# Attention outputs scaled after one permuting product, and an inverse Fourier sum taken as separate products

**Profile.** One profiled execution on the slowest core, in us unless ns is written; L12 is line 12 of the kernel. 1 busy time (PEld: TensorE's weight loads), 2 busy tenths in 40 slices (PEclk: granted clock), 3 DMA queues, 4 the chain that ended last, 5 costly groups with the idle time before them and its releaser, 6 DMA issues.

```text
span 114.5 us, 2814 instructions; the slowest of 8 cores (113.5 to 114.5 us)
## 1 busy us (share of the span) xinstructions
PE 102.6 (90%) x1078; PEld 83.3 (73%) x1078; DVE 57.2 (50%) x167; ACT 67.9 (59%) x170; POOL 39.8 (35%) x77
## 2 busy tenths in 40 slices
PE   6879997999999899998799988999989999998770
PEld 4657885886877677896687777796857789986660
DVE  5597777875611280025354879761118401147462
ACT  3768689796796453447486259969646341055710
POOL 7687999500057365003079990000003000000000
PEclk9999999999999999999999999999999999999999
DMA  3822557812999999300035784000000000000002
GB/s 81 155 69 75 175 167 201 205 31 24 140 328 344 321 337 347 157 0 0 0 96 183 192 226 105 0 0 0 6 0 0 0 6 0 0 3 0 6 0 69
DMA packets 6643, 11.59 MB, mean 101 GB/s; under 512 B 1462, under 2 KB 4990, under 8 KB 6502
## 3 DMA queue, kind: packets, MB, share of 16 engines
q1 hardware_dynamic: 5264, 8.76, 26.9%
q0 software_dynamic: 1280, 2.53, 8.0%
q10 hardware_dynamic: 86, 0.12, 0.4%
HBM read 6.65 MB, written 0.20 MB: 60 GB/s over the span
## 4 chain that ended last, share of the span: by engine, by line
PE 75%; DVE 11%; ACT 6%; issue 3%; DMA 3%; POOL 0%; POOLq 0%; DVEq 0%; ACTq 0%
PE bank L1077 9%; PE bank L1010 8%; PE bank L1085 7%; PE bank L1027 6%; PE bank L983 5%; PE bank L944 5%; DVE neg_max L517 4%; PE bank L980 3%; PE bank L955 3%; PE bank L924 3%; DMA x<-in_x 3%; PE bank L1066 3%; PE bank L1098 3%; PE bank L1041 2%; PE bank L1216 2%
## 5 line engine op out<-in xcount | busy, mean ns | idle before, releaser
L517 DVE TENSOR_REDUCE neg_max<-bank 98x2 f32<-98x392 f32 (+1 forms) x36 | 20.4, 603 | 6.5 <-PE bank L983 4.9
L742 ACT ACTIVATE PT<-bank 98x392 f32<-98x392 f32 (+1 forms) x30 | 14.5, 510 | 3.3 <-PE bank L1010 2.8
L388 POOL TENSOR_TENSOR rstd<-veps,half_pow 128x1 f32<-128x1 f32 x8 | 4.4, 555 | 30.5 <-DVE veps L472 30.4
L1010 PE MATMUL bank<-q_aug,k_aug 127*98 127x196 f32 (+1 forms) x96 | 14.5, 270 | 0.0
L1010 PEld LDWEIGHTS bank<-q_aug,k_aug 127*98 127x98 f32 (+1 forms) x96 | 11.7, 178 | 0.8 <-ACT PT L742 0.6
L1077 PE MATMUL bank<-yT,w_up 128*128 128x256 f32 (+1 forms) x48 | 10.9, 381 | 0.5 <-DVE yT L533 0.5
L983 PE MATMUL bank<-k_aug,q_aug 127*98 127x196 f32 x48 | 9.0, 285 | 1.8 <-DVE neg_max L517 1.2
L1077 PEld LDWEIGHTS bank<-yT,w_up 128*128 128x128 f32 (+1 forms) x48 | 8.9, 189 | 2.2 <-DVE yT L533 1.0
L983 PEld LDWEIGHTS bank<-k_aug,q_aug 127*98 127x98 f32 x48 | 5.8, 164 | 4.5 <-DVE neg_max L517 3.1
L770 ACT ACTIVATE hidden<-bank 128x256 f32<-128x256 f32 x12 | 4.6, 383 | 7.3 <-PE bank L1077 7.3
L733 ACT ACTIVATE q_aug<-bank 4x784 fp32r<-4x784 f32 (+1 forms) x12 | 7.0, 582 | 2.0 <-PE bank L992 1.9
(11 more groups left out here) (124 smaller groups left out, 198.4 us busy)
## 6 DMA issues: line engine op xcount, KB each, us to landing
w_up<-in_w_up SPq DMA_DIRECT2D x2, 768.0 KB, 10.0
w_down<-in_w_down SPq DMA_DIRECT2D x2, 576.0 KB, 11.3
w_mix<-in_w_mix SPq DMA_DIRECT2D x1, 1032.0 KB, 16.6
k_aug<-st POOLq DMA_DIRECT2D x16, 64.0 KB, 2.4
q_aug<-st SPq DMA_DIRECT2D x12, 64.0 KB, 2.5
q_aug<-st POOLq DMA_DIRECT2D x12, 64.0 KB, 2.3
q_aug<-st_r SPq DMA_DIRECT2D x12, 56.0 KB
q_aug<-st_r POOLq DMA_DIRECT2D x12, 56.0 KB, 2.5
```

Of the source, the lines that this page charges most:

```text
L517: v.tensor_reduce(dst, src.rearrange("p (r m) -> p r m", r=2), AX.X, ALU.max, negate=True).then_inc(S["max"], 1)
L742: s.activation(PT[0:rows, p % PT_SLOTS, 0:m], bank[P2_BANK[p % 3]][0:rows, 0:m], ACT.Exp).then_inc(S["exp"], 1)
L1010: last = t_.matmul(b[0:keys, at:at + m], of(k_aug, j)[0:ROWS, e, c + keys * k:c + keys * k + keys], of(q_aug, j)[0:ROWS, e, c:c + m], star ...
```

**Starting point.**

| what | before |
|---|---|
| median of 3 runs | 117.08 us (116.35 to 117.35) |
| the profiled execution | 116.35 us, span 114.5 us on the slowest core |
| spans of the 8 cores | 113.5 to 114.5 us |
| granted TensorE clock | 0.997 to 1.000 |
| TensorE (PE) busy | 102.6 us, 90% |
| weight loads (PEld) busy | 83.3 us |
| VectorE (DVE) busy | 57.2 us, 50% |
| ScalarE (ACT) busy | 67.9 us, 59% |
| chain that ended last | PE 75%, DVE 11%, ACT 6%, issue 3%, DMA 3% |

**Task.**

```python
attn = softmax(q * scale @ k.T + rel_h + rel_w)       # per head
out = attn @ v                                        # (196, 16) per head
x = shortcut + (out, heads side by side) @ proj_w + proj_b
x = x + gelu(layernorm(x) @ lin1_w + lin1_b) @ lin2_w + lin2_b
...
# each Fourier layer, per block of 24 channels (complex)
xf = rfft2(x)
o1 = relu(xf @ w1 + b1)
o2 = softshrink(o1 @ w2 + b2, 0.01)
x = irfft2(o2) + x
```

**Change tried.** Scaling of the attention outputs: GpSimd makes once a permuted identity, `spreader`. For each quad one fp32 product of 256 columns with it puts the 64 rows of outputs in partitions 0 to 63 and the 64 rows of their sums in partitions 64 to 127 of a bank half. VectorE takes the reciprocal of those 64 x 256 sums and multiplies the outputs with it straight into `oT`. The four transposes of a quad, the reciprocal of 128 x 8 elements, the 128 x 128 multiplication and ScalarE's copy into `oT` are gone. Successive quads use the two halves of bank 7, and each product waits for the quad before to be in `oT`.

Fourier part: the first piece of the second layer's modes is not summed with the first layer's. Its inverse products take the two apart: one pair with the first layer's piece times 16 (`o2_times`), one with the second layer's piece. Eight inverse products take the place of six.

```diff
@@ -184,8 +184,8 @@
         o_nat = sb("o_nat", [128, QUADS, TOK])
-        inv_sum = sb("inv_sum", [128, QUADS, TILES, 4])
-        o_tok = sb("o_tok", [128, QUADS, TILES, 4 * HD])
+        spreader = sb("spreader", [128, 128])
+        o_inv = sb("o_inv", [64, QUADS, TOK])
         oT = sb("oT", [128, 2, TOK])
@@ -202,6 +202,7 @@
         o2_sum = sb("o2_sum", [128, 3, C])
+        o2_times = sb("o2_times", [FC[0], C])
         o1 = sb("o1", [128, 4, FC[0] + SLOT])
@@ -212,13 +213,14 @@
                    s_mm=18, max=18, mt_mm=UNITS, neg=UNITS, st_mm=15, exp=15, pv=UNITS, o_copy=3,
-                   z_mm=3, inv_sum=3, o_tok=3, oT_mm=3, oT=3, proj=2, x1=2, x2=2, x2_mm=4, x2_dve=2, x2_act=2,
+                   spread=3, inverse=3, oT=3, proj=2, x1=2, x2=2, x2_mm=4, x2_dve=2, x2_act=2,
                    up=MC, gelu=MC, down=2,
                    fwd_done=4, xf_dve=2, xf_act=2, mix1_done=4, relu_act=2, relu_dve=2, relu_next=4, first_done=1, rest_done=1,
-                   mix2_pair=2, over_pair=2, added=2, changed=2, both=2, paired=2, alone=2, shrunk=3,
+                   mix2_pair=2, over_pair=2, added=2, changed=2, both=2, paired=2, alone=2, times=1, shrunk=3,
                    first_over=1, rest_over=1, first_ready=2, rest_ready=1, inv_done=2, f_out=2)
...
         preset = sem("preset")
+        spreader_ready = sem("spreader_ready")
         darkened = sem("darkened")
@@ -433,6 +435,10 @@
                     send(pool, "pool", l, copy)
+                if l == 0:
+                    g_.tensor_copy(spreader[:, :].rearrange("p (h e d) -> p h e d", h=2, e=4),
+                                   ident.rearrange("p (e h d) -> p h e d", e=4, h=2)).then_inc(spreader_ready, 1)
+                    pool.wait_ge(spreader_ready, 1)
                 if l + 1 < LAYERS:
@@ -516,16 +522,15 @@
-            def reciprocals(l, j):
-                need(dve, "z_mm", l, j + 1)
-                v.reciprocal(inv_sum[:, j, :, :], bank[7][:, 0:TOK].rearrange("p (t e n) -> p t e n", t=TILES, e=4)[:, :, :, HD])\
-                    .then_inc(S["inv_sum"], 1)
-
-            def divide(l, j):
-                need(dve, "inv_sum", l, j + 1)
-                v.tensor_tensor(o_tok[:, j, :, :].rearrange("p t (e c) -> p t e c", e=4),
-                                bank[7][:, 0:TOK].rearrange("p (t e n) -> p t e n", t=TILES, e=4)[:, :, :, 0:HD],
-                                inv_sum[:, j, :, :].unsqueeze(3).to_broadcast([128, TILES, 4, HD]), ALU.mult).then_inc(S["o_tok"], 1)
+            def invert(l, j):
+                need(dve, "spread", l, j + 1)
+                v.reciprocal(o_inv[:, j, :], bank[7][64:128, TOK * (j % 2):TOK * (j % 2) + TOK]).then_inc(S["inverse"], 1)
+
+            def place_o(l, j):
+                need(dve, "inverse", l, j + 1)
+                rows = 64 * (j % 2)
+                v.tensor_tensor(oT[rows:rows + 64, j // 2, :], bank[7][0:64, TOK * (j % 2):TOK * (j % 2) + TOK], o_inv[:, j, :], ALU.mult)\
+                    .then_inc(S["oT"], 1)
@@ -582,8 +587,8 @@
                         if cut(U) and 3 <= U and t == 1:
-                            reciprocals(l, quad(U) - 1)
-                            divide(l, quad(U) - 1)
+                            invert(l, quad(U) - 1)
+                            place_o(l, quad(U) - 1)
                 for t in range(TILES):
@@ -649,16 +654,22 @@
                                            op0=ALU.add, op1=ALU.min).then_inc(ready, 1)
+                elif k == 0:
+                    v.scalar_tensor_tensor(out=shrunk[0:rows, at, :], in0=src, scalar=LAMBDA, in1=over[0:rows, at, :],
+                                           op0=ALU.add, op1=ALU.min).then_inc(ready, 1)
                 else:
...
                                            op0=ALU.add, op1=ALU.min).then_inc(S["shrunk"], 1)
-                    need(dve, "shrunk", 0, k + 1)
+                    need(dve, "shrunk", 0, k)
                     v.scalar_tensor_tensor(out=o2_sum[0:rows, at, :], in0=o2[0:rows, at, :], scalar=RATIO, in1=shrunk[0:rows, at, :],
...
                     shrink(f, k)
+                if f == 0:
+                    need(dve, "first_ready", 0, 1)
+                    v.tensor_scalar(o2_times[:, :], o2[0:FC[0], 1, :], RATIO, None, ALU.mult).then_inc(S["times"], 1)
             for t in range(TILES):
@@ -744,11 +755,6 @@
                 s.activation(o_nat[:, j, :], bank[4][:, 0:TOK], ACT.Copy).then_inc(S["o_copy"], 1)
-
-            def place_o(l, j):
-                need(act, "oT_mm", l, j + 1)
-                rows = 64 * (j % 2)
-                s.activation(oT[rows:rows + 64, j // 2, :], bank[7][0:64, TOK:2 * TOK], ACT.Copy).then_inc(S["oT"], 1)
@@ -825,8 +831,6 @@
                             copy_o(l, quad(U) - 1)
-                        if cut(U) == 0 and 4 <= U and t == 3:
-                            place_o(l, quad(U) - 2)
                 warm(ACT.Gelu)
@@ -1028,18 +1032,14 @@
-            def transpose_o(l, j):
+            def spread_o(l, j):
+
                 need(pe, "o_copy", l, j + 1)
                 need(pe, "oT", l, j)
-                for t in range(TILES):
-                    last = t_.transpose(bank[7][:, 128 * t:128 * t + 128], o_nat[:, j, 128 * t:128 * t + 128], ident[:, :])
-                last.then_inc(S["z_mm"], 1)
-
-            def transpose_out(l, j):
-                need(pe, "o_tok", l, j + 1)
-                for t in range(TILES):
-                    last = t_.transpose(bank[7][0:64, TOK + 128 * t:TOK + 128 * t + 128], o_tok[:, j, t, :], ident[:, :])
-                last.then_inc(S["oT_mm"], 1)
+                pe.wait_ge(spreader_ready, 1)
+                at = TOK * (j % 2)
+                t_.matmul(bank[7][:, at:at + TOK], spreader[:, :], o_nat[:, j, :], start=True, stop=True)\
+                    .then_inc(S["spread"], 1)
@@ -1151,16 +1151,13 @@
                             values(l, U - 4 + t)
-                        if U in (4, UNITS) and t == 3:
-                            transpose_out(l, quad(U) - 2)
                         if cut(U) and 3 <= U and t == 1:
-                            transpose_o(l, quad(U) - 1)
+                            spread_o(l, quad(U) - 1)
                         if U == UNITS + 1 and t == 0:
...
                         if U == UNITS + 2 and t == 0:
-                            transpose_out(l, QUADS - 1)
                             project_out(l, 1)
@@ -1205,9 +1202,9 @@
-            def back(rows, at, t):
-                return t_.matmul(bank[2 + t][:, 0:C], inv[0:rows, at, 128 * t:128 * t + 128], o2_sum[0:rows, at, :],
-                                 start=(at == 1), stop=(at == 0))
+            def back(rows, at, t, modes):
+                return t_.matmul(bank[2 + t][:, 0:C], inv[0:rows, at, 128 * t:128 * t + 128], modes,
+                                 start=(modes is times), stop=(at == 0))
@@ -1248,13 +1245,17 @@
             last.then_inc(S["rest_done"], 1)
+            times = o2_times[:, :]
+            need(pe, "times", 0, 1)
+            for t in range(TILES):
+                back(FC[0], 1, t, times)
             for z in range(2):
...
                 for t in range(TILES):
-                    back(FC[0], 1 + z, t)
+                    back(FC[0], 1 + z, t, (shrunk, o2_sum)[z][0:FC[0], 1 + z, :])
             need(pe, "rest_ready", 1, 1)
             for t in range(TILES):
-                back(2 * SLOT, 0, t).then_inc(S["inv_done"], 1)
+                back(2 * SLOT, 0, t, o2_sum[:, 0, :]).then_inc(S["inv_done"], 1)
...
```

**Estimate beforehand.** A serial chain between engines at each attention stage's end was taken to bound the kernel: 3.3 us lost over two layers, less 0.15 us in the Fourier tail and some slack, gave 119.8 us; range 115.3 to 120.9 us.

**Effect.** The edit cost 5.7% of the run time.

The kernel became slower: 123.62 us median against 116.42 us of the kernel before on the same chip, of twelve executions each. The ratio is 1.0566 (95% interval 1.0529 to 1.0603), or 6.6 us. The prediction had 119.8 us and a range up to 120.9; it started from 117.08 us, the median of three executions, so that it forecast a loss of 2.7 us.

What follows compares the result with a forecast made beforehand.

Steps and rivals of the forecast that it cites:

- a long reciprocal decides: End of each attention stage: VectorE's reciprocal costs per column, 7.5 ns each, about 2.05 us for 256 columns.
- The wait at full clock: End of each attention layer: projection part 1 starts about 1.65 us later, 3.3 us over two layers.
- the second quad's reciprocal would hold up the last quad's product: End of attention: second quad's reciprocal ends at 37.25, its multiplication at 37.7 us; only then the last quad's product runs.
- slack that no row showed: Whole kernel: shorter reciprocals or other slack may take part of the loss; 0.4 us was taken off.
- what TensorE's clock does behind the wait: Work after each attention stage: the prediction gave no clock term; everything in the layer simply shifts with projection part 1.
- The strongest rival: Reciprocal: fixed latency, one column per clock, 0.47 us; 0.75 us a layer gained, about 115.4 us; over 1% faster: 0.39.
- The Fourier part: Fourier tail: TensorE's added pair fills an idle gap, others skip the wait for the sum; end some 0.15 us sooner.

**Why the prediction had the direction and missed the size.**

**The main cause.** The change puts a reciprocal of 256 columns, 1.76 us of VectorE, into the serial end of each attention layer, where TensorE has nothing else to do. This costs twice. The wait itself costs 2.5 us: with filler products for TensorE in the wait and the reciprocal kept, the kernel took 118.93 us against 116.29 before (ratio 1.0213), with clocks of 0.997 or more on all cores. And the idle time makes TensorE's granted clock fall to 0.50 behind the wait on most of the cores: without the fillers the ratio is 1.0566, another 4.1 us. With a copy in place of the reciprocal, the division left out, the kernel took 115.41 us (ratio 0.9896).

How often the clock fell follows TensorE's idle time at the end of a layer. Each execution gives eight cores; the table counts all executions for which the clocks were taken, the last row in another session than the rest:

| kernel | TensorE's idle time at the end of layer 1 | cores with a mean clock under 0.99 | under 0.98 |
|---|---|---|---|
| before | 0.47 us | 0 of 152 | 0 |
| before, Fourier part of the change | 0.47 us | 1 of 80 | 0 |
| changed, copy for the reciprocal | 0.32 us | 3 of 88 | 2 |
| changed, fillers in the waits | 0.16 us | 0 of 32 | 0 |
| before, pause on VectorE | 1.17 and 0.47 us | 21 of 32 | 2 |
| changed | 0.49 and 1.65 us | 67 of 96 | 43 |

**That a long reciprocal decides was right.** The prediction read from 208 ns for 8 columns that it costs per column, 2.05 us for 256, and gave the other reading, a fixed latency, as the way to 115.4 us. It measured 1.759 us; if the cost is a straight line in the columns, that is (1759 - 208) / 248 = 6.25 ns a column, where the two-operand rows have (425 - 177) / 228 = 1.09 ns. (The prediction put 1.04 ns for the latter.) The estimate was 17% long because it took 148 ns as the fixed part and the two measured points give 158 ns: 10 ns spread over 8 columns became 1.25 ns on each of 256. The Trainium skill, "VectorE: DVE Perf Modes", in its walkthrough of the 8-slice pipeline, says that the reciprocal runs as an iterative divide with a repeat count of 8. The trace agrees that it isn't a one-pass operation, but 5.7 times the cost of a column of the two-operand operation is what it shows.

**The wait at full clock was about right, somewhat too long.** Forecast: projection part 1 starts 1.65 us later in each layer, 3.3 us in all, less 0.15 us in the Fourier part. With the fillers it started 1.4 us later in each layer (mean of eight cores), 2.8 us in all, less 0.27 us. The reciprocal was 0.29 us too long in the forecast, twice in a layer; in part that was made good by the permuting product, which took 0.51 and 0.68 us where the forecast had 0.45 to 0.55. That the second quad's reciprocal would hold up the last quad's product was seen and is there: TensorE idles 0.49 us before that product and 1.65 us before projection part 1. The forecast then took 0.4 us off for slack that no row showed. That its 2.7 us of loss stand so near to the 2.5 of the wait is partly luck.

**The step that failed is the one left out: what TensorE's clock does behind the wait.** The sum took all later work at its old durations and so put this term at nothing; it measured 4.1 us. On the slowest core four records of unchanged products took 1.28 us in place of 0.65 behind the wait, and a stretch of 3 us there was granted 0.50. In the profiled execution one core kept 1.000 and spanned 116.1 us, four had 0.986 and 118.2 to 118.6 us, and the slowest 0.972 and 121.0 us. In each of the twelve executions at least one core kept its clock and at least three did not, and the slowest of the eight sets the time. The Trainium skill, "TensorE: Matmul & The Clock Gate", Part 1, says that the array's clock is gated by how busy it has been. The kernel with fillers agrees (0.997 or more on every core), and so does the kernel before with 1.2 to 1.3 us of plain copies added on VectorE at this place, which took 119.93 us with clocks of 0.985 and 0.986 on five cores in the profiled execution.

**The strongest rival** had 115.4 us for a reciprocal of one column per clock. The copy in its place has about that rate, 0.43 us, and the kernel with it took 115.41 us. That the two figures meet is luck: the rival forecast a gain of 1.65 us from 117.08, and the kernel gained 1.2 us by its ratio. From the last quad's product to projection part 1 it took 1.57 us, where the rival had 1.5. So the sum for the rest of the dataflow was sound in its main step and somewhat too generous, and the reading of the reciprocal decided between the two.

**The Fourier part** was forecast as 0.15 us and shortened the end by 0.27 us in the traces; timed alone it gave a ratio of 0.9986 (0.9962 to 1.0009), too small to be told from nothing.

What stays open: why one core's clock falls behind the same wait after which another's stays; what TensorE waited for in the middle of the second layer in the kernel with the copy, where one core idled 0.73 us and was then granted 0.50 for some 10 us, while another idled 1.09 us and kept 1.000; and what makes a core fall further than the others, as in four of the changed kernel's executions one core had 0.894 to 0.931 and the time was 126.4 to 130.4 us.

**What to carry to other kernels.**

Before a small operation is widened, find its cost per column: a reciprocal of 8 columns hid a rate of 6.25 ns in 208 ns, and moving the scaling ahead of the transpose made it 32 times wider. When a change adds a wait during which TensorE is idle, price the clock too, on the slowest of the cores: here it cost 4.1 us beside a wait of 2.5 us, and filler products in the wait took it away. The kernel before already puts such products (`keep_warm`) into other waits; a change that moves or adds a wait needs them at the new place. A dataflow that gained 1% with a cheap operation in the place of the reciprocal shows where the loss came from; it doesn't show that the division can be had at that price.

**What the runs showed of the hardware.**

- VectorE's reciprocal took 208 ns for 128x8 and 1759 ns for 64x256, 158 ns and 6.25 ns a column if a straight line joins them; a copy of the same 64 x 256 out of PSUM took 426 ns.
- Behind waits of 0.49 and 1.65 us close together at the end of a layer the granted clock went to 0.50 on seven of eight cores of the profiled execution, for about 3 us on core 3 and about 6 us on core 6; the same program on core 0 kept 1.00.
- With a pause of 1.2 to 1.3 us added to the kernel before, five of eight cores fell once and none twice in the profiled execution. Over all executions about as many cores were touched as in the changed kernel (21 of 32 against 67 of 96), but few had a mean clock under 0.98 (2 against 43).
- With filler products in the same waits, no core of four executions was under 0.997.
